# Local attention: projections of one batch issued between the scores of the batch in front of it, and the first tile's scores on 64 columns

### Which function is being tuned?

```python
h = shift_token(x)                                 # half of the channels from the token before
q, k, v = split(h @ wqkv)                          # 8 heads of 64
q, k = l2norm(q) * qs, l2norm(k) * ksc
q, k = q*cos*scale + rotate_half(q)*sin*scale, k*cos/scale + rotate_half(k)*sin/scale
sim = 8 * q @ k.T                                  # windows of 64 queries, 128 keys
sim = where(mask, -max, sim)
x = x + (softmax(sim) @ v) @ wo
x = x + (a * gelu(g)) @ w2 + b2                    # a, g = layernorm(shift_token(x)) @ w1 + b1
```

### Which lines change?

The jobs of stream s are put in another order on every engine. While batch n goes through its first three projections, the scores of batch n-1's first tile follow; then batch n's other three projections, the scores of n-1's second tile, and only then the transposes of batch n's q and k. So the scores of a batch come one batch later in the stream, beside the projections of the next. The v copy of ScalarE gets one more wait, for the DMA that read the same buffer two batches before. The first tile's scores become sixteen products with 64 queries each, as the second tile's are. VectorE issues norms, shift (maximum and subtraction), reciprocal and rotation in the matching order, GpSimd its turning and its division. The TURNS strings of all five engines are replaced, in layer 0's part too. The numbers of the other products, copies and transfers stay.

```diff
@@ -1128,7 +1128,13 @@
     l_ff = sim_t[:].rearrange("p t h n -> p (t h n)")[:, 0:len(HBLK) * W].rearrange("p (f n) -> p f n", n=W)
 
     e_jobs = ["h", "q", "kv0", "kv1", "mat", "rd0", "rd1", "at", "out", "h2", "ff0", "ff1", "ff2", "ff3", "out2"]
-    a_jobs = ["x_t", "q0", "k0", "v0", "q1", "k1", "v1", "qt0", "kt0", "qt1", "kt1", "s00", "s01", "s10", "s11"]
+
+    a_jobs = []
+    for n in range(LF * B + 1):
+        now, last = n < LF * B, n > 0
+        a_jobs += [(n, j) for j in ("x_t", "q0", "k0", "v0") if now] + [(n - 1, j) for j in ("s00", "s01") if last]
+        a_jobs += [(n, j) for j in ("q1", "k1", "v1") if now] + [(n - 1, j) for j in ("s10", "s11") if last]
+        a_jobs += [(n, j) for j in ("qt0", "kt0", "qt1", "kt1") if now]
     o_jobs = ["pt00", "pt01", "o0", "pt10", "pt11", "o1", "wo"]
     f_jobs = ["h2_t", "g0", "g1", "g2", "a0", "a1", "a2", "w2"]
     mix_jobs = []
@@ -1136,7 +1142,7 @@
         mix_jobs += [(2 * k, j) for j in o_jobs] + [(2 * k + 1, j) for j in o_jobs] + [(k, j) for j in f_jobs]
     G, R, M = over.slots_banks, over.read_banks, over.moe_banks
     e_all = [(n, j) for n in range(LF * NP) for j in e_jobs]
-    Lo = Banks(ctx, nc, "scores", psum[0:2], [(n, j) for n in range(LF * B) for j in a_jobs], before=[(G, 0), (G, 1)])
+    Lo = Banks(ctx, nc, "scores", psum[0:2], a_jobs, before=[(G, 0), (G, 1)])
     En = [Banks(ctx, nc, "enc0", psum[2:4], e_all, before=[(G, 2), (R, 0)]),
           Banks(ctx, nc, "enc1", psum[4:6], e_all, before=[(R, 1), (M, 0)])]
     Ff = Banks(ctx, nc, "mix", psum[6:8], mix_jobs, before=[(M, 1), (M, 2)])
@@ -1319,60 +1325,72 @@
                 yield
 
         def scores():
-            for n in range(LF * B):
+            def project(n, t):
                 lf, b = n // B, n % B
-                if lf == 0:
-                    pe.wait_ge(SP["x_loc"], b // 2 + 1)
...
+                for a, name in enumerate("qkv"):
+                    job = (n, f"{name}{t}")
+                    Lo.wait_free(pe, job)
+                    Lo.is_filled(pe.matmul(Lo.tile(job)[:], l_h[:, t * P:(t + 1) * P], l_w[lf][:, a * INNER:(a + 1) * INNER],
+                                           start=True, stop=True), job)
+                    yield
+
+            def turn(n, t):
+                pe.wait_ge(SL["rotated"], NT * n + t + 1)
...
+            def score(n, t):
                 if n == 0:
                     pe.wait_ge(masks, 2)
...
-                    jobs = [(n, f"s{t}{a}") for a in range(2)]
-                    mask = window_b[:, t, :].unsqueeze(1).to_broadcast([P, NB, P])
-                    for job in jobs:
-                        Lo.wait_free(pe, job)
-                    for j in range(NB):
-                        for i in range(2 if t else 1):
-                            for a, job in enumerate(jobs):
-                                rows, at = slice(FDH * a, FDH * (a + 1)), slice(j * P, (j + 1) * P)
-                                if t == 0:
-                                    pe.matmul(Lo.tile(job)[:, at], q_t[rows, j, 0:P], k_t[rows, j, 0:P], start=(j == 0), stop=False)
-                                else:
-                                    pe.matmul(Lo.tile(job)[WIN * i:WIN * (i + 1), at], q_t[rows, j, P + WIN * i:P + WIN * (i + 1)],
-                                              k_t[rows, j, WIN * (i + 1):WIN * (i + 1) + P], start=(j == 0), stop=False)
-                    for job in jobs:
-                        Lo.is_filled(pe.matmul(Lo.tile(job)[:], ident_b[:], mask, start=False, stop=True), job)
-                    yield
+                for u in range(t + 1):
+                    Lo.wait_emptied(pe, (n, f"qt{u}"))
+                    Lo.wait_emptied(pe, (n, f"kt{u}"))
+                jobs = [(n, f"s{t}{a}") for a in range(2)]
+                mask = window_b[:, t, :].unsqueeze(1).to_broadcast([P, NB, P])
+                for job in jobs:
+                    Lo.wait_free(pe, job)
+                for j in range(NB):
+                    for i in range(2):
+
+                        keys, at = slice(WIN * (i + 1) if t else 0, WIN * (i + 1) + P if t else P), slice(j * P, (j + 1) * P)
+                        for a, job in enumerate(jobs):
+                            rows = slice(FDH * a, FDH * (a + 1))
+                            pe.matmul(Lo.tile(job)[WIN * i:WIN * (i + 1), at], q_t[rows, j, t * P + WIN * i:t * P + WIN * (i + 1)],
+                                      k_t[rows, j, keys], start=(j == 0), stop=False)
+                for job in jobs:
+                    Lo.is_filled(pe.matmul(Lo.tile(job)[:], ident_b[:], mask, start=False, stop=True), job)
+                yield
+
+            for n in range(LF * B + 1):
+                for t in range(NT):
+                    if n < LF * B:
+                        yield from project(n, t)
+                    if n:
+                        yield from score(n - 1, t)
+                if n < LF * B:
+                    for t in range(NT):
+                        yield from turn(n, t)
 
...
@@ -1495,41 +1513,54 @@
         def scores():
             over.slots_over(act)
             act.wait_ge(h_zero, 1)
...
+                job = (n, f"v{t}")
+                if n >= 2:
+                    Ff.wait_filled(act, (n - 2, f"o{t}"))
+                    act.wait_ge(SL[f"v_mid{n % 2}"], 32 * (n // 2))
...
+            def exponentials(n, t):
+                for a in range(2):
+                    Lo.wait_emptied(act, (n, f"s{t}{a}"))
+                for h in range(FH):
+                    last = act.activation(sim[:, t, h, :], sim[:, t, h, :], ACT.Exp, accum_out=sim_sum[:, t, h:h + 1])
+                last.then_inc(SL["exp"], 1)
+                yield
+
+            for n in range(LF * B + 1):
+                for t in range(NT):
+                    if n < LF * B:
+                        yield from copy_in(n, t)
+                    if n:
+                        yield from exponentials(n - 1, t)
+                if n < LF * B:
+                    for t in range(NT):
+                        yield from copy_turned(n, t)
 
         def mix():
...
@@ -1625,28 +1656,35 @@
                     yield
 
         def scores():
-            for n in range(LF * B):
...
+            def divide(n, t):
+                pool.wait_ge(SL["reciprocal"], NT * n + t + 1)
+                pool.tensor_tensor(sim[:, t], sim[:, t], sim_rec[:, t].unsqueeze(2).to_broadcast([P, FH, P]), ALU.mult).then_inc(SL["weights"], 1)
+                yield
+
+            for n in range(LF * B + 1):
+                for t in range(NT):
+                    if n < LF * B:
+                        yield from turn(n, t)
+                    if n:
+                        yield from divide(n - 1, t)
 
         def mix():
...
@@ -1794,34 +1832,45 @@
                 dve.wait_ge(SL["rnorm"], NT * n + t + 1)
                 dve.tensor_tensor(qk[:, t], sq[:, t], rnorm[:, t, :].unsqueeze(2).to_broadcast([P, 2 * FH, FDH]), ALU.mult).then_inc(SL["rotated"], 1)
 
-            for n in range(LF * B):
-                if n % B == 0:
-                    dve.wait_ge(rots, n // B + 1)
-                norms(n, 0)
-                yield
-                norms(n, 1)
-                yield
...
+            for n in range(LF * B + 1):
+                for t in range(NT):
+                    if n < LF * B:
+                        if n % B == 0 and t == 0:
+                            dve.wait_ge(rots, n // B + 1)
+                        norms(n, t)
+                        yield
                     if n:
-                        Ff.wait_filled(dve, (n - 1, f"pt{t}1"))
-                    for a in range(2):
-                        job = (n, f"s{t}{a}")
-                        ins = dve.tensor_tensor(sim[:, t, a:FH:2, :], Lo.tile(job)[:].rearrange("p (h k) -> p h k", k=P),
-                                                sim_max[:, t, a, :].unsqueeze(2).to_broadcast([P, FH // 2, P]), ALU.subtract)
-                        Lo.is_emptied(ins, job)
-                    yield
-                for t in range(NT):
-                    dve.wait_ge(SL["exp"], NT * n + t + 1)
-                    dve.reciprocal(sim_rec[:, t], sim_sum[:, t]).then_inc(SL["reciprocal"], 1)
+                        shift(n - 1, t)
+                        yield
+                    if n and t:
+                        reciprocal(n - 1, 0)
+                        yield
+                if n < LF * B:
+                    rotate(n, 0)
+                    yield
+                if n:
+                    reciprocal(n - 1, 1)
+                    yield
+                if n < LF * B:
+                    rotate(n, 1)
                     yield
 
         def mix():
...
 TURNS = {
     "sync": (
-        "ggrgrgrgrgrgrgwsrsrwrwxsxsxsxsxsxsxsxsxsxsxsxsxsxszzzzxxzzzz"),
+        "ggrgrgrgrgrgrgwsrsrwrwxsxsxsxsxsxsxsxsxsxsxsxssxxszzzxzxzzz"),
     "tensor": (
...
```

(163 more changed lines are left out.)

69 lines of the change are left out of this document (10 added, 59 removed).

### What did one profiled run look like?

One profiled execution on the slowest core, in us unless ns is written; L12 is line 12 of the kernel. 1 busy time (PEld: TensorE's weight loads), 2 busy tenths in 40 slices (PEclk: granted clock), 3 DMA queues, 4 the chain that ended last, 5 costly groups with the idle time before them and its releaser, 6 DMA issues.

```text
span 1204.1 us, 26796 instructions
## 1 busy us (share of the span) xinstructions
PE 1059.1 (88%) x10016; PEld 777.0 (65%) x10032; DVE 958.6 (80%) x2142; ACT 692.9 (58%) x1724; POOL 583.8 (48%) x542
## 2 busy tenths in 40 slices
PE   4987998989999999698899899889988989997987
PEld 3665776767776777466656666466665655764664
DVE  2767778888878887889987977698796888779885
ACT  4362647474747464465666566556766657556453
POOL 3033232333233332747855667367665568275542
PEclk8998999999999999889989999899999999999999
DMA  5021000010001000100500000000000000000001
GB/s 180 2 65 53 12 2 23 2 24 2 15 2 24 2 15 2 36 15 18 176 6 8 13 12 10 3 12 12 10 12 3 13 12 10 3 11 12 19 22 36
DMA packets 25566, 27.25 MB, mean 23 GB/s; under 512 B 8496, under 2 KB 20288, under 8 KB 25440
## 3 DMA queue, kind: packets, MB, share of 16 engines
q1 hardware_dynamic: 25008, 24.77, 7.3%
q10 hardware_dynamic: 432, 0.79, 0.2%
HBM read 16.11 MB, written 2.10 MB: 15 GB/s over the span
## 4 chain that ended last, share of the span: by engine, by line
PE 49%; DVE 26%; ACT 10%; issue 8%; POOL 3%; another core or an unknown queue 1%; DMA 1%; POOLq 0%; SPq 0%; DVEq 0%; ACTq 0%
PE bank L615 4%; PE bank L1342 4%; PE bank L1314 4%; PE bank L606 4%; PE bank L607 3%; PE bank L1306 3%; PE bank L479 3%; ACT sim L1530 3%; PE bank L565 2%; PE bank L1449 2%; DVE l_sq L1787 2%; DVE norm L1783 1%; DVE l_sq L1793 1%; PE bank L459 1%
## 5 line engine op out<-in xcount | busy, mean ns | idle before, releaser
L832 POOL TENSOR_TENSOR y<-y,part 128x256 f32<-128x256 f32 x128 | 97.5, 762 | 231.2 <-ACT part L746 229.2
L746 ACT ACTIVATE part<-bank,mix 128x128 f32<-128x128 f32 x272 | 85.2, 370 | 89.5 <-PE bank L615 80.9
L1640 POOL TENSOR_TENSOR l_turned<-l_qk,l_rot 128x256 f32<-128x256 f32 x128 | 117.0, 945 | 14.1 <-ACT l_qk L1508 14.1
L1648 POOL TENSOR_TENSOR sim<-sim,sim_rec 128x1024 f32<-128x1024 f32 x32 | 60.6, 1897 | 99.6 <-DVE sim_rec L1824 99.6
L1644 POOL TENSOR_TENSOR rnorm<-norm,half_pow 128x16 f32<-128x16 f32 x32 | 105.9, 3308 | 2.6 <-DVE norm L1784 1.2
L1342 PE MATMUL bank<-l_w,l_h 128*128 128x512 f32 x192 | 93.0, 612 | 5.4 <-ACT l_h L1502 4.2
L615 PE MATMUL bank<-w_down_t,hid 128*128 128x128 f32 x544 | 89.8, 290 | 6.4 <-DVE hid L1013 5.5
L615 PEld LDWEIGHTS bank<-w_down_t,hid 128*128 128x128 f32 x544 | 76.7, 195 | 25.5 <-issue 15.7
L737 ACT ACTIVATE tanh_g<-bank 128x256 f32<-128x256 f32 x136 | 53.0, 389 | 65.4 <-PE bank L607 55.3
L1530 ACT ACTIVATE sim<-sim 128x128 f32<-128x128 f32 x256 | 75.2, 296 | 22.0 <-DVE sim L1818 21.9
L606 PE MATMUL bank<-xn_t,w_in_t 128*128 128x256 f32 x272 | 86.8, 401 | 0.2 <-issue 0.2
(11 more groups left out here) (262 smaller groups left out, 2943.2 us busy)
## 6 DMA issues: line engine op xcount, KB each, us to landing
l_v<-l_v SPq DMA_DIRECT2D x32, 128.0 KB, 2.3
e_w<-L_attn_w SPq DMA_DIRECT2D x4, 768.0 KB, 7.2
w_in_t<-L_ffn_w_in SPq DMA_DIRECT2D x4, 512.0 KB, 5.9
kv_chunks<-kv SPq DMA_DIRECT2D x128, 16.0 KB
l_wm<-L_ffn_w SPq DMA_DIRECT2D x2, 789.0 KB, 8.3
l_w<-L_ffn_w SPq DMA_DIRECT2D x2, 768.0 KB, 9.5
w_down_t<-L_ffn_w_down SPq DMA_DIRECT2D x4, 256.0 KB, 6.4
e_row<-L_attn_row SPq DMA_DIRECT2D x2, 512.0 KB, 5.6
```

Source lines behind the costliest of these rows:

```text
L746: last = act.activation(part[:, n % 2, t, :], M.tile(job)[:, t * D:(t + 1) * D], ACT.Copy, scale=mix[:, p, t, e:e + 1])
L832: ins = pool.tensor_tensor(y[:, p], y[:, p], part[:, n % 2], ALU.add)
L1640: last = pool.tensor_tensor(turned[:, t, hs, to], qk[:, t, hs, src], by, ALU.mult)
L1648: pool.tensor_tensor(sim[:, t], sim[:, t], sim_rec[:, t].unsqueeze(2).to_broadcast([P, FH, P]), ALU.mult).then_inc(SL["weights"], 1)
```

### How fast was the old version?

| | |
|---|---|
| time, median of 3 (range) | 1205.49 us (1201.71 to 1216.61) |
| the profiled execution's own time | 1206.74 us |
| its span | 1204.1 us |
| TensorE matmul busy | 1059.1 us, 88% |
| VectorE busy | 958.6 us, 80% |
| ScalarE busy | 692.9 us, 58% |
| GpSimd busy | 583.8 us, 48% |
| chain that ended last | PE 49%, DVE 26%, ACT 10%, issue 8% |

### What happened to the run time?

Change in run time: +1.6%.

The changed kernel takes 1227.13 us in the median (1223.66 to 1232.94), 1.0159 times the kernel before [1.0083, 1.0236], whose median over its runs beside it is 1207.74 us. That is 19 us more, where a gain was forecast; the kernel is slower, but whether by more than 2% the interval (0.8% to 2.4%) leaves open.

The account below looks back on a forecast made before the run. TensorE was taken to pace layer 1, busy 479.7 of 540 us, so reordering could take at most about 73 us there. 1205.5 less 19 (gaps) and 4 (narrower products) is about 1182, taken as 1184 us, range 1164 to 1209.

Parts of the forecast that it names:

- The step that failed: Layer 1, TensorE's gaps: two thirds of the changed stream's 19.1 us of waits come back, plus some 6 us from other streams.
- the 13 that were forecast: Layer 1, changed stream: about 13 us regained of TensorE's 19.1 us waiting for rotated q and k, copies and shifted tokens.
- The 19 us of the forecast: Layer 1: gain from TensorE's gaps, about 13 us in the changed stream and 6 in others, of 73 us at most.
- The rival that was named: Projections stand behind VectorE's drain of both score banks, 0.8 us twice over 16 batches, no gaps regained: 1228 us; no separate chance.
- The term for the narrower products: First tile's scores in the 64-query form: 1.11 us a batch for 1.35, saving 4 us over 16 batches.
- Layer 0's strings: Layer 0's changed order, which no row prices; one reason for taking 1184 us where the sum gave about 1182.

### Why was the prediction wrong?

The forecast was 1184 us (1164 to 1209), a gain of 1.8%. Measured were 1227 us, 1.6% slower.

**The main cause.** In the new order VectorE takes the reciprocal of the softmax sums directly ahead of a rotation of q and k. The reciprocal releases GpSimd's division of the weights, which reads and writes 1024 elements per partition in SBUF, while VectorE adds and multiplies two SBUF tensors. They hold each other up for whole instructions: the rotation's last product takes 2.80 us in the median where it took 1.23, and the division 2.76 where it took 1.90; 21 of the 32 products took 2.8 us or more. TensorE needs both results, and its waits for them from 600 us on rose from 9.7 to 17.2 us (q and k) and from none to 11.5 (weights). In the changed kernel with the division replaced by two fills, which take the engine for as long but read nothing, these waits were 5.9 and 5.4 us, the product took 1.22 again, and the kernel took 1201.3 us. The difference of the two ratios, 1.0159 and 0.9939, is 2.2% of the kernel before, about 26 us (17 to 36 when their intervals are combined). That is the price of the division's reads in the changed kernel.

**How much of it the change brought.** The kernel before paid a part of this price already. With the division cut to 8 of 128 keys it took 7 us less and its VectorE was busy for 936.2 us in place of 958.6, because there the division had held up small instructions of the encoder. The same cut brought 29 us in the changed kernel. So the new order added some 21 us of collision by this pair of runs (the four ratios give 1.8%), and between 19 and 26 by the fills, since no run has the fills in the kernel before. What the change did was to move the collision: from small instructions of the encoder (TensorE's wait for the one that cost it most, `e_kv_mat`, was 7.4 us before and 3.8 with the division cut there) to two results for which TensorE now waits 28.7 us.

**The step that failed.** The prediction said that of the 19.1 us of TensorE's waits in the changed stream (rotated q and k, their copies, shifted tokens) two thirds would come back, because the scores of the batch in front would lie between the pieces of the long chain from projection to transpose, and that 6 us more would come from the other streams. It took the pieces to keep their lengths, and it put the waits that a new order makes at nothing in its sum. The waits for shifted tokens and for copied k did shrink, from 4.2 and 5.2 us to 0.4 each. The one that the argument was built on, for rotated q and k, grew by 7.5 us. With the collision taken out by the fills the three came to 7.0 us, 12 less than before, close to the 13 that were forecast: so far the idea was sound. But even then TensorE waited 11.2 us behind the drained banks and 5.4 us for the weights, where it had waited for neither, and its idle time from 600 us to the end was 69 us against 73 before. The 19 us of the forecast were not there without the collision either.

**What could have been seen.** The prediction never asked which GpSimd instruction the new order of VectorE would release at the head of the rotation. The diff had it: in VectorE's loop each reciprocal stands directly ahead of a rotation. The profile before had the sign too. VectorE's `e_kv_mat`, 0.23 us in the median, took up to 1.80 us beside a division, and TensorE's second longest wait from 600 us on, 7.4 us, was for it; the product with the rotary table took 1.3 us for a pair in some tiles and over 1.8 in those in which GpSimd multiplied from the same tiles. The Trainium skill's page "SBUF — State Buffer", section "Who interferes with whom", names two SBUF inputs against a GpSimd instruction that reads SBUF, under an exclusive lock. The traces agree for the sum and the product of the rotation, and the fills, which only write, ran free of it beside the same VectorE instructions.

**The rival that was named.** The prediction gave 1228 us for projections that stand behind the draining of both banks, at 0.8 us twice a batch. The time came out almost there, and that is luck. The wait appeared, 11.1 us in four pieces and not in thirty-two, yet it was still 11.2 us in the two runs of the changed kernel that took 1198 us (division on 8 keys) and 1201 us (fills). So it does not account for the gap that these runs closed; it may well account for gains that never came.

**The term for the narrower products** was 4 us. With them alone the kernel before took 0.9974 [0.9953, 0.9995] of its time, 3 us less. It was right in kind and, within the interval, in size.

**Layer 0's strings** were left unpriced. With them alone the kernel before took 0.9908 [0.9873, 0.9942] of its time, 11 us less. This gain hid about a third of what the rest of the change lost.

**What delaying the division costs.** With one more wait in the changed kernel, which holds the division until the rotation is done, the rotation was left alone and VectorE was busy 18 us less, and still the kernel took 1247.4 us, 20 us more than the changed one. TensorE waited 24.9 us for the weights in place of 11.5, GpSimd's later work for the encoder came late (VectorE waited 18.2 us for it in place of 6.7), and the delayed divisions met the encoder's instructions (`e_kv_mat` 16.8 us in sum in place of 7.2). So VectorE's busy time is no measure of what the collision costs; which result comes late decides.

**The account.** Layer 0's order (-11), the narrow products (-3) and 21 us of added collision leave some 12 us of the +19 unexplained, and with 26 us of collision they leave 7. They belong to the new order of layer 1 without the collision, if the parts add up. The 11 us behind the drained banks are the likeliest place, but no run took them away, so this stays open. Nor did any run move the reciprocal so that the division falls between two rotations.

### What carries over to other kernels?

When an order is changed, list for each engine not only what stands behind what, but which instruction of another engine each semaphore lets go, and what runs beside it. A GpSimd instruction that reads large SBUF tiles should not be released at the head of VectorE work with two SBUF inputs on which TensorE waits. To tell a collision from plain length, put in its place an instruction that is as long and only writes, and do so in both kernels, since the old order may collide as well. In a forecast, write down the waits that the new order makes beside those that it takes away. When a colliding pair is pulled apart by a wait, look at what stands behind the waiting instruction on its engine and at which result the next engine needs first; here the wait cost more than the collision.

### What did the runs show of the hardware?

Where GpSimd's division met VectorE's sum or product, the block was by whole instructions and went both ways. A division on 64 elements per partition, 0.28 us alone, took 1.16 us in the median when it was issued during VectorE's sum of 1.2 us. The two fills (0.96 us each) beside the same sum and product slowed neither. VectorE's TENSOR_SCALAR instructions of the encoder were held too: in the kernel before `e_kv_mat` took up to 1.80 us, 0.23 in the median.

Not every GpSimd instruction that reads SBUF held VectorE for its length. In the kernel before the power of 128x16 elements ran from 637.46 to 640.36 us, and the sum of two SBUF tensors beside it took 1.23 us, as alone:

```profile
637.46 2.90 POOL L1644 TENSOR_TENSOR rnorm<-norm,half_pow 128x16 f32<-128x16 f32 x1
```

```profile
637.61 1.23 DVE L1793 TENSOR_TENSOR l_sq<-l_sq,l_turned 128x1024 f32<-128x1024 f32 x1 [0.30 <-POOL l_turned L1640]
```

In the changed kernel the mean granted clock of TensorE between 600 and 1140 us was 0.96, against 0.98 before and 0.98 with the fills. The lower clock came and went with the longer gaps, so the 26 us contain it; no run separates the two.
